# Two compares of each table read their row numbers from PSUM with tensor_tensor, the others from SBUF with tensor_scalar

### Which function is being tuned?

```python
e = jnp.stack([tbl_0[ids[:, 0]], ..., tbl_25[ids[:, 25]]], axis=1)
combined = jnp.concatenate([dense[:, None, :], e], axis=1)      # 512 x 27 x 128
interactions = jnp.einsum('bfd,bgd->bfg', combined, combined)
z = interactions[:, iu, ju]                                     # upper triangle, 351
h = jnp.concatenate([z, dense], axis=1)                         # 479
h = jnp.maximum(h @ W_top1 + b_top1, 0.0)                       # 512
h = jnp.maximum(h @ W_top2 + b_top2, 0.0)                       # 256
y = h @ W_top3                                                  # 1
```

### What does the change do?

Three things are changed. A bank of PSUM that held the transposed pairs also holds a float copy of the row numbers (written once at the start by one more VectorE copy for each of the two table sizes). For k = 2 and k = 5 of each table, 18 of VectorE's 66 compares, the instruction is tensor_tensor with that PSUM column broadcast over the samples as its second operand, where it was tensor_scalar with a scalar from SBUF. The start waits for the new copies as well. The order of the instructions, the ids read from SBUF and the one-hot written to SBUF stay.

```diff
+    FROM_PSUM = (2, 5)
...
-        pairs_t_ps = ps("pairs_t_ps", [K, KP, P])
+        pairs_t_bank = ps("pairs_t_bank", [P, QUAD, P])
+        pairs_t_ps = pairs_t_bank[0:K, 0:KP, :]
+        row_ps = {k: pairs_t_bank[0:TROWS, KP, i * P // 2:i * P // 2 + k] for i, k in enumerate(sorted(set(CHUNKS)))}
...
-                    last = nc.vector.tensor_scalar(one_hot[:, c % SLOTS, start:], ids_all[0:TROWS, s % LOADS, start:],
-                                                   row_of[n][:, k:k + 1], None, ALU.is_equal)
+                    if k in FROM_PSUM:
+                        last = nc.vector.tensor_tensor(
+                            one_hot[:, c % SLOTS, start:], ids_all[0:TROWS, s % LOADS, start:],
+                            row_ps[n][:, k:k + 1].to_broadcast([TROWS, BATCH - start]), ALU.is_equal)
+                    else:
+                        last = nc.vector.tensor_scalar(
+                            one_hot[:, c % SLOTS, start:], ids_all[0:TROWS, s % LOADS, start:],
+                            row_of[n][:, k:k + 1], None, ALU.is_equal)
                     last.then_inc(one_hot_ready, 1)
...
             for rows in row_int:
-                last = nc.vector.tensor_copy(row_of[rows.shape[1]][:], rows[:])
-                last.then_inc(row_of_ready, 1)
+                nc.vector.tensor_copy(row_of[rows.shape[1]][:], rows[:]).then_inc(row_of_ready, 1)
+                nc.vector.tensor_copy(row_ps[rows.shape[1]], rows[:]).then_inc(row_ps_ready, 1)
             dve.wait_ge(row_of_ready, len(row_int))
+            dve.wait_ge(row_ps_ready, len(row_int))
```

More of the change, by code:

```diff
@@ L186, in dlrm_tower @@
         row_of_ready = sem("row_of_ready")
+        row_ps_ready = sem("row_ps_ready")
         ids_all_in = [sem(f"ids_all_in{i}") for i in range(LOADS)]
@@ L409, in copy_pairs @@
                 act.wait_ge(pairs_transposed, t + 1)
-                nc.scalar.copy(pairs_t[:], pairs_t_ps[:]).then_inc(pairs_t_ready, 1)
+                nc.scalar.copy(pairs_t[:], pairs_t_ps).then_inc(pairs_t_ready, 1)
             def layer1(t):
```

### What does the profiler show before the change?

How to read it: one execution, slowest core, us unless ns; L and a number is a source line. 1 busy time by engine, 2 the same in 40 slices (tenths; PEclk the granted TensorE clock), 3 DMA queues, 4 the chain that set the end, 5 groups by cost and what they waited for, 6 DMA issues and landing times.

```text
span 113.1 us, 3408 instructions
## 1 busy us (share of the span) xinstructions
PE 91.9 (81%) x1491; PEld 79.7 (70%) x1491; DVE 51.4 (45%) x119; ACT 45.5 (40%) x81; POOL 71.2 (63%) x78
## 2 busy tenths in 40 slices
PE   4908999995999999779999560699973995759993
PEld 4906878884888887569998450399962794649991
DVE  1048999999999999026021061002105220017020
ACT  5071749998978974100622032220401504000223
POOL 3777777777777878777677767776777771000000
PEclk9995999999999999999999998559999999976999
DMA  2799999998898998222112221211222111000000
GB/s 57 205 292 267 268 265 275 281 233 249 255 230 232 297 229 251 54 68 54 52 46 62 59 52 46 68 48 46 52 68 54 52 51 42 6 6 0 0 0 7
DMA packets 6429, 13.80 MB, mean 122 GB/s; under 512 B 2147, under 2 KB 2659, under 8 KB 6414
## 3 DMA queue, kind: packets, MB, share of 16 engines
q1 hardware_dynamic: 4206, 9.05, 29.8%
q0 software_dynamic: 2208, 4.53, 15.6%
HBM read 13.57 MB, written 0.00 MB: 120 GB/s over the span
## 4 chain that ended last, share of the span: by engine, by line
POOL 60%; issue 20%; PE 12%; DMA 4%; POOLq 1%; ACT 0%
POOL emb L267 60%; PE mlp_ps L523 3%; PE gram_ps L624 3%; PE mlp_ps L572 2%; DMA emb<-in_tbl_dram,ids_sb 2%; PE ring L572 2%; DMA ids_sb<-in_ids_dram 2%; POOLq L124 1%; PE ring L584 1%; PE ring L592 0%; PE ring L487 0%; PE pairs_t_ps L535 0%; ACT y_row L431 0%
## 5 line engine op out<-in xcount | busy, mean ns | idle before, releaser
L267 POOL DMA_INDIRECT emb<-in_tbl_dram,ids_sb x69 | 70.2, 1018 | 22.1 <-issue 20.7
L302 DVE TENSOR_SCALAR one_hot<-ids_all,row_of 125x512 fp32r<-125x512 int32 (+1 forms) x66 | 27.8, 470 | 4.2 <-DMA ids_all<-in_picked_ids_dram 4.2
L509 PE MATMUL ring<-one_hot,table_hi 125*128 125x512 f32 (+1 forms) x66 | 18.1, 418 | 2.9 <-ACT table_hi L371 2.9
L624 PE MATMUL gram_ps<-feat_t 128*32 128x32 f32 x1024 | 14.0, 203 | 5.7 <-issue 5.2
L394 ACT COPY feat_t<-ring 128x512 f32<-128x512 f32 (+2 forms) x20 | 11.0, 574 | 18.9 <-PE ring L487 18.9
L487 PE MATMUL ring<-identity,emb 128*128 128x128 f32 x69 | 11.0, 286 | 9.1 <-DMA emb<-in_tbl_dram,ids_sb 7.1
L347 DVE STREAM_TRANSPOSE pairs<-gram_ps 128x864 f32<-128x864 f32 x4 | 7.6, 1889 | 23.6 <-PE gram_ps L624 23.6
L624 PEld LDWEIGHTS gram_ps<-feat_t 128*32 128x32 f32 x1024 | 11.9, 116 | 8.0 <-issue 6.9
L509 PEld LDWEIGHTS ring<-one_hot,table_hi 125*128 125x128 f32 x66 | 12.6, 201 | 5.7 <-ACT table_hi L371 3.1
L487 PEld LDWEIGHTS ring<-identity,emb 128*128 128x128 f32 x69 | 8.2, 145 | 11.2 <-DMA emb<-in_tbl_dram,ids_sb 8.2
L509 PE MATMUL ring<-one_hot,table_lo 125*128 125x512 f32 (+1 forms) x66 | 16.0, 383 | 0.0
(11 more groups left out here) (33 smaller groups left out, 66.8 us busy)
## 6 DMA issues: line engine op xcount, KB each, us to landing
table_raw<-in_tbl_dram SPq DMA_DIRECT2D x7, 448.0 KB
ids_all<-in_picked_ids_dram SPq DMA_DIRECT2D x9, 256.0 KB, 5.9
table_raw<-in_tbl_dram SPq DMA_DIRECT2D x2, 560.0 KB
emb<-in_tbl_dram,ids_sb POOLq DMA_INDIRECT x69, 4.4
w1p_sb<-in_w_pairs_dram SPq DMA_DIRECT2D x1, 702.0 KB
w_sb<-in_w_dram SPq DMA_DIRECT2D x1, 512.0 KB
table_raw<-in_tbl_dram SPq DMA_DIRECT2D x7, 52.0 KB
dense_t<-in_dense_dram SPq DMA_DIRECT2D x1, 256.0 KB, 5.7
```

The source lines that it names most:

```text
L267: pool.indirect_dma_start(emb[t][:, f - 1, :], None, tables[f - 1], bass.IndirectOffsetOnAxis(ap=ids_sb[:, t, f - 1:f], axis=0),).then_inc ...
L302: last = nc.vector.tensor_scalar(one_hot[:, c % SLOTS, start:], ids_all[0:TROWS, s % LOADS, start:], row_of[n][:, k:k + 1], None, ALU.is_e ...
L509: last = nc.tensor.matmul(ring[n % RING][:, first:TILES, :], part[:, s % PARTS, k * D:(k + 1) * D], rows, start=(k == 0 and part is table_hi),
L624: last = nc.tensor.matmul(gram_ps[BLK * c:BLK * (c + 1), g, :], sample, sample, start=True, stop=True)
```

### What were the times without the change?

| what | value |
|---|---|
| time, median of 3 runs (lowest to highest) | 116.86 us (115.73 to 117.75) |
| time of the profiled execution | 114.89 us |
| its span in the profile | 113.1 us |
| PE busy | 91.9 us (81%) |
| VectorE (DVE) busy | 51.4 us (45%) |
| ScalarE (ACT) busy | 45.5 us (40%) |
| GpSimd (POOL) busy | 71.2 us (63%) |
| VectorE busy from 16 to 41 us | 25.00 of 25.00 us |
| indirect DMA issues, first to last start | 2.8 to 92.9 us |
| mean granted TensorE clock | 0.94 |

### What was predicted before the run?

The prediction took GpSimd's string of 69 gathers to set the end. From 116.9 us it subtracted 3.0 us of gather time given back, making 113.9 us, and predicted 114.0 us, with a range of 112.3 to 117.0 us.

### What happened to the run time?

New time over old: 1.0198, so slower.

The change made the kernel slower: the median is 116.37 us (115.73 to 117.16, 12 runs) against 115.19 us for the kernel before (113.47 to 122.7, 12 runs). The ratio of the runs is 1.0198, with a 95% interval of 1.0152 to 1.0243. Runs in which the chip was disturbed are left out of every ratio, here six of the kernel before (115.73 us and more), so that this ratio is larger than the 1.010 of the two medians, which are of all runs.

What follows compares the result with a forecast made beforehand.

Steps and rivals of the forecast that it cites:

- The gathers set the end: GpSimd's 69 gathers end the kernel: waits run through them for 60% of the span, issue adds most of another 20%.
- tensor_scalar keeps GpSimd waiting and costs 5.0 us: While VectorE makes one-hots, tensor_scalar keeps GpSimd from memory: 33 x (1.097 - 0.945) = 5.0 us of the chain.
- A compare that reads PSUM leaves GpSimd alone: Assumed for the 18 of 66 VectorE compares taken out of tensor_scalar; the expected 3 us gain depends on it.
- So a little over half of the 5.0 us comes back: 3 us: On GpSimd's gathers: 18 of 66 compares leave tensor_scalar, their longest row falls from four to two, 3 us return.
- VectorE gets 3.6 to 4.5 us longer: In the selection: tensor_tensor 676 ns against tensor_scalar 479 ns, 18 x 0.2 = 3.6 us, perhaps 4.5 us with PSUM's access.
- TensorE's waits hold most of that: TensorE's waits for gathers ahead of the last group absorb most of the 3.6 to 4.5 us later selection.
- The two extra copies at the start cost nothing on GpSimd: At the kernel's start, the two extra copies add no time on GpSimd.
- The way to a slower kernel that it named: PSUM compares hold GpSimd equally, selection 4.5 us longer, TensorE can't recover: 119 us; chance of over 2% slower 0.08.

### Why was the prediction wrong?

It forecast 114.0 us, about 3 us less than before; the change made the kernel slower, by a ratio of 1.0198 (1.0152 to 1.0243). That the measured 116.37 us lies inside the stated range of 112.3 to 117.0 us is luck: the range was laid around a starting time of 116.9 us, the median of three runs, where the median of twelve is 115.19 us.

The main cause: the gathers on GpSimd run in step with VectorE's work for one table (its cycle), three gathers to a table both before and after, and the change lengthened that work from 4.04 to 4.51 us. Three gathers that nothing holds need 3.75 us, so in the steady part each of these tables lost 0.3 us of the path that sets the end before and 0.8 us after. Call surplus what the 69 gathers take beyond the 0.945 us of a gather that nothing holds. Beside the seven tables of 1,000 rows it went from 2.2 to 4.5 us; beside the last two tables, of 1,250 rows, it fell from 2.6 to 1.4 us; in all it went from 5.0 to 6.0 us. The last gather was issued at 93.76 us instead of 92.86, and the span grew by the same 0.9 us.

Two kernels show that the length of the cycle does it. With all 66 compares left by tensor_scalar and nearly as much VectorE time added by short copies that touch no SBUF (cycle 4.49 us), the surplus was the same 6.0 us, 4.6 and 1.3 us in the two parts, and the last gather was issued at 93.74 us. With longer copies, so that four gathers fitted into a cycle of 5.26 us, the surplus fell to 3.6 us. A third kernel, with five compares of each table from PSUM, fitted four gathers into 5.12 us and had 2.6 us. Beside the seven tables the kernels' losses follow what a cycle leaves over after a whole number of gathers; they do not follow the number of compares by tensor_scalar. The whole surplus follows it less well, as the last two tables have a pattern of their own: with the two compares by tensor_tensor from SBUF, the cycle was 4.46 us and the surplus 8.2 us, 3.3 us of it beside the last two tables.

The steps of the prediction in turn:

- *The gathers set the end.* Right before and after: the chain of waits goes through them for 60% and 61% of the span.
- *tensor_scalar keeps GpSimd waiting and costs 5.0 us.* The size of the loss is right. Incomplete in who does it: with no tensor_scalar compare left the surplus was still 4.7 us, and a gather that starts during the table's subtraction ended 0.90 us after it gave way. The Trainium skill, page "SBUF — State Buffer", section "Who interferes with whom", says of VectorE that an instruction with two SBUF inputs "contends with a GpSimd instruction that reads SBUF". The trace agrees: 1.36 us for such a gather, 0.95 us for one beside compares from PSUM.
- *A compare that reads PSUM leaves GpSimd alone.* Right: a gather beside PSUM compares took 0.95 us. With the same instruction reading its row number from SBUF, a gather that ran into it took 1.46 us and ended 0.9 us after it gave way. The same section of the Trainium skill has it that a VectorE instruction with at most one SBUF input, outside the two-port modes, does not contend with GpSimd; the 0.95 us agree.
- *So a little over half of the 5.0 us comes back: 3 us.* This is the step that failed. It took the loss as the share of time in which gathers are held. The surplus came out 1.0 us larger instead of 3 us smaller, since what was still held sufficed to keep the gathers in step with a longer cycle. The reason given with it, that the longest row of tensor_scalar compares shrinks from four to two, misread the trace a little: the longest row before is five shorter ones in the last table.
- *VectorE gets 3.6 to 4.5 us longer.* Right: from one compare to the next it is 0.60 us with PSUM and 0.40 us without, 18 x 0.2 = 3.6 us; VectorE's busy time rose by 4.5 us, and its last subtraction ended at 49.9 us instead of 45.5. What comes on top of 3.6 us is not PSUM's access, as the prediction had it: the compare took 0.66 us in the mean with its second input in PSUM or in SBUF. The 48 compares left by tensor_scalar took 487 ns in the mean instead of 470; that gathers hold some of them up is the likely reason.
- *TensorE's waits hold most of that.* Right: its waits for gathers fell from 7.1 to 4.4 us, and the chain still ends through the last gather. What the step missed is that the added VectorE time comes back on GpSimd, through the cycle.
- *The two extra copies at the start cost nothing on GpSimd.* Right: the first gather was issued at 2.78 us, before at 2.84 us.
- The way to a slower kernel that it named was another: the PSUM compare holds GpSimd like the old one, TensorE can't make up the longer selection, and the time is 119 us. Neither happened, as the steps above show. It had the direction of the outcome, and another mechanism than the one that the runs show.

Open is how much of this the time shows. The pair of profiles explains 0.9 us, the medians over all runs differ by 1.2 us, and the ratio stands for 1.7 to 2.8 us. The two other kernels whose gathers lost 6.0 and 6.1 us and were issued last at 93.74 and 93.78 us had ratios of 1.0041 (0.9970 to 1.0112, short copies) and 1.0012 (0.9935 to 1.0090, compares 1 and 4 from PSUM) against the kernel before beside them, so a slowdown of 2% is not confirmed by them. The kernel before was profiled once, with a span of 113.1 us, and in the eight later executions that its ratios use the span was 111.6 to 114.3 us. Its long gathers beside the last two tables (1.45, 2.22 and 1.62 us) are not special to that execution, as the change has one of 1.71 us there and the kernel with compares from SBUF one of 2.42 us; but whether they come out the same each time is not shown, and the seven tables alone would make 2.3 us of difference. Nor was it tried to remove the subtraction, and what gathers access at which moment is read only from how long they were held.

### What carries over to other kernels?

When two engines hold each other up in a loop, look at the timeline for a repeating pattern before taking a share of the loss: if they have fallen in step, the cost per turn is the longer loop less the whole number of the shorter ones that fit into it, and a change that removes some of the holds can give nothing back or make it worse. An instruction that leaves the other engine free but takes half as long again lengthens the loop, and that has to be put into the same sum. To find out which instruction holds a string of gathers, replace all of them by one form and read single gathers: here one kernel showed that PSUM compares hold none and the subtraction does. And measure whether the path that is relieved still sets the end: with the last gather issued 1.35 us earlier than in the kernel before, the kernel with long copies was slower by a ratio of 1.0246, as its end had moved to TensorE and VectorE.

### What did the runs show of the hardware?

- A gather that started while a subtraction with two SBUF inputs ran ended 0.90 us after that gave way (27.32, 28.61 us with all compares from PSUM; 28.98 us with the change). A gather caught late by tensor_scalar ended 0.20 us after the next instruction of another form began (26.03 us with the change; the 2.22 us gather of the kernel before, which ended at 40.48 us, 0.20 us after a subtraction began). In these cases the subtraction held the beginning of a gather and tensor_scalar a moment near its end. Not every gather beside tensor_scalar waits: that of 33.46 us with the long copies took 0.97 us though three such compares ran back to back from 33.43 to 34.71 us.
- The hold goes both ways: a single tensor_scalar compare of 512 elements at 29.94 us, beside the gather of 28.98 us, took 0.55 us, where 0.48 us is usual, and with the long copies one compare of each cycle took 0.67 us, which makes the cycle 0.2 us longer.
- More VectorE time, with nothing taken away, made the last gather 1.35 us earlier than in the kernel before (91.51 against 92.86 us); 1.3 us of this lie beside the last two tables.
- A tensor_tensor compare of 512 elements had the same pace with its second input in PSUM or in SBUF, 0.60 us from one to the next; the place of that input mattered to GpSimd alone (1.46 us for the gather that ran into the compare from SBUF, 0.95 us for one beside compares from PSUM).
